# Window attention with GroupNorm: a softmax reciprocal as exp(-ln), and head sums, normalisation and layouts moved between engines

### What is the reference?

```python
# x: (8, 128, 224, 224) float32; windows of 7x7, N = 49 tokens; 4 heads of 32 channels
v = groupnorm(x, 32 groups, eps=1e-5)
q, k, v = split(einsum('bcxy,oc->boxy', windows(v), w_qkv))
scores = einsum('bnhd,bmhd->bnmh', q, k) * 32**-0.5
attn = softmax(scores, axis=-1)              # over the 4 heads
out = einsum('bnmh,bmhd->bnhd', attn, v)
result = x + einsum('bchw,oc->bohw', unwindow(out), w_proj)
```

### Which lines change?

The exponentials and their sums are stored with the four heads side by side (`expd` becomes [pair, head]); the subtraction on VectorE reads PSUM with the heads' stride and writes in that order. VectorE sums the heads with one reduction, in the place of the reciprocal. ScalarE takes the logarithm of the sum and the exponential of its negative, with one table set loaded at the start. GpSimd no longer adds heads; it normalises the unit's pixels for the values (before: ScalarE), and its attention multiply reads exponentials in order and writes `att` with the heads' stride. On TensorE the waits for the second query and key copies become one, and the waits for free scores and for normalised pixels stand ahead of the attention. ScalarE's order in an iteration changes, and so does the order of the last units.

```diff
-        expd = sb("expd", [P, EXPS, NH, PN])
+        expd = sb("expd", [P, EXPS, PN, NH])
...
-            def sum_halves(u):
...
-                pool.tensor_tensor(half[:, :, :], a[:, 0:2, :], a[:, 2:4, :],
-                                   ALU.add).then_inc(s_half, 1)
...
-            def sum_heads(u):
...
-                pool.tensor_tensor(den[:, u % 2, :], half[:, 0, :], half[:, 1, :],
-                                   ALU.add).then_inc(s_den, 1)
+            def normalise(u):
+
+                pool.wait_ge(s_v_ps, 2 * (LEAD_V + u - RING + 1))
+                pool.tensor_scalar(unit_tokens(u), by_window(unit_pixels(u)), coef[:, 0:1], coef[:, 1:2],
+                                   ALU.mult, ALU.add).then_inc(s_xn, 1)
...
-                pool.tensor_tensor(att[:, u % RING, :, :], expd[:, u % EXPS, :, :],
-                                   rden[:, u % 2, :].unsqueeze(1).broadcast_to([P, NH, PN]),
+                pool.tensor_tensor(att[:, u % RING, :, :].rearrange("p h n -> p n h"),
+                                   expd[:, u % EXPS, :, :],
+                                   rden[:, u % EXPS, :].unsqueeze(2).broadcast_to([P, PN, NH]),
                                    ALU.mult).then_inc(s_last if u == TAIL + 1 else s_att, 1)
...
-            steps([(sum_halves, -2), (sum_heads, -2), (next_low_part, 1), (normalise_attention, -3)])
+            steps([(normalise_attention, -3), (normalise, -1), (next_low_part, 2)])
...
+            act.preload_act_table_set("natural_log_exp_and_others")
...
-            def normalise(u):
-                loaded(u)
-
-                act.wait_ge(s_v_ps, 2 * (LEAD + u - RING + 1))
-                act.activation(unit_tokens(u), by_window(unit_pixels(u)), ACT.Identity,
-                               scale=coef[:, 0:1], bias=coef[:, 1:2]).then_inc(s_xn, 1)
...
+            def log_of_denominator(u):
+                act.wait_ge(s_den, u + 1)
+                act.activation(den[:, u % 2, :], den[:, u % 2, :], ACT.Ln).then_inc(s_ln, 1)
+
+            def reciprocal(u):
+                act.wait_ge(s_ln, u + 1)
+
+                need(act, s_o_ps, LEAD + u - EXPS + 1 if u >= EXPS else 0)
+                act.activation(rden[:, u % EXPS, :], den[:, u % 2, :], ACT.Exp,
+                               scale=-1.0).then_inc(s_r, 1)
...
-                   (normalise, -2), (copy_attended, -4), (next_high_part, 2), (exp, -1),
-                   (copy_first_v, -2), (copy_second_v, -2)], NUNIT - 1)
...
+                   (next_high_part, 2), (copy_attended, -4), (exp, -1), (log_of_denominator, -2),
+                   (copy_first_v, -2), (copy_second_v, -2), (reciprocal, -2)])
...
-                pe.wait_ge(s_q_copied[1], 1).then_inc(s_q_copied[1], -1)
-                pe.wait_ge(s_k_copied[1], 1).then_inc(s_k_copied[1], -1)
-                pe.wait_ge(s_free, 1).then_inc(s_free, -1)
+                pe.wait_ge(s_second, 2).then_inc(s_second, -2)
...
                 second_q(t)
                 second_k(t)
+                pe.wait_ge(s_free, 1).then_inc(s_free, -1)
+                pe.wait_ge(s_xn, 1).then_inc(s_xn, -1)
                 with pe.If(turn >= ATTEND_FROM):
                     attend(t - 4)
                 scores(t)
...
                 dve.tensor_tensor(expd[:, u % EXPS, :, :],
-                                  smax[:, :].unsqueeze(1).broadcast_to([P, NH, PN]),
-                                  ps_s[:, :, 0:PN], ALU.subtract).then_inc(s_sub, 1)
+                                  smax[:, :].unsqueeze(2).broadcast_to([P, PN, NH]),
+                                  ps_s[:, :, 0:PN].rearrange("p h n -> p n h"),
+                                  ALU.subtract).then_inc(s_sub, 1)
...
-            def reciprocal(u):
-
-                dve.wait_ge(s_den, u + 1)
-                dve.reciprocal(rden[:, u % 2, :], den[:, u % 2, :]).then_inc(s_r, 1)
+            def sum_of_heads(u):
+                dve.wait_ge(s_e, u + 1)
+
+                need(dve, s_r, u - 1)
+                dve.tensor_reduce(den[:, u % 2, :], expd[:, u % EXPS, :, :], AX.X,
+                                  ALU.add).then_inc(s_den, 1)
...
-            steps([(add_first_residual, -5), (add_second_residual, -5), (reciprocal, -2),
+            steps([(add_first_residual, -5), (add_second_residual, -5), (sum_of_heads, -2),
                    (low_of_attended, -4), (max_of_heads, 0), (subtract_max, 0)])
```

More of the change, by code:

```diff
@@ L57, in window_attention_groupnorm_kernel @@
     TAIL = NUNIT - 4
-    LEAD_P = (LEAD + 2, LEAD + 1)
-    VALUES_FROM, ATTEND_FROM = 1, 2
+    LEAD_P = (LEAD, LEAD + 1)
+    LEAD_V = LEAD + 2
+    ATTEND_FROM = 2
     ctx = ExitStack()
@@ L104, in window_attention_groupnorm_kernel @@
         values = sb("values", [P, RING, PAIRS, C])
-        expd = sb("expd", [P, EXPS, NH, PN])
+        expd = sb("expd", [P, EXPS, PN, NH])
         att = sb("att", [P, RING, NH, PN])
         smax = sb("smax", [P, PN])
-        half = sb("half", [P, 2, PN])
         den = sb("den", [P, 2, PN])
-        rden = sb("rden", [P, 2, PN])
+        rden = sb("rden", [P, EXPS, PN])
         att_high = sb("att_out_high", [P, 2, PAIRS, 2, N], FP32R)
@@ L150, in window_attention_groupnorm_kernel @@
         s_e = sem("exp_ready")
-        s_half = sem("half_sums_ready")
         s_den = sem("denominator_ready")
+        s_ln = sem("denominator_log_ready")
         s_r = sem("reciprocal_ready")
@@ L160, in window_attention_groupnorm_kernel @@
         s_xn = sem("unit_normalised")
-        s_k_copied = [sem(f"octet{o}_k_copied") for o in range(2)]
-        s_q_copied = [sem(f"octet{o}_q_copied") for o in range(2)]
+        s_k_copied = sem("octet0_k_copied")
+        s_second = sem("octet1_q_and_k_copied")
+        s_q_copied = sem("octet0_q_copied")
         s_v_copied = [sem(f"octet{o}_v_copied") for o in range(2)]
@@ L296, in _ @@
             pool.wait_ge(s_cp, COEF_STEPS).then_inc(s_shift, 1)
-            def sum_halves(u):
-                a = expd[:, u % EXPS, :, :]
-                pool.wait_ge(s_e, u + 1)
-                need(pool, s_den, u)
-                pool.tensor_tensor(half[:, :, :], a[:, 0:2, :], a[:, 2:4, :],
-                                   ALU.add).then_inc(s_half, 1)
-            def sum_heads(u):
-                pool.wait_ge(s_half, u + 1)
-                need(pool, s_r, u - 1)
-                pool.tensor_tensor(den[:, u % 2, :], half[:, 0, :], half[:, 1, :],
-                                   ALU.add).then_inc(s_den, 1)
+            def normalise(u):
+                pool.wait_ge(s_v_ps, 2 * (LEAD_V + u - RING + 1))
+                pool.tensor_scalar(unit_tokens(u), by_window(unit_pixels(u)), coef[:, 0:1], coef[:, 1:2],
+                                   ALU.mult, ALU.add).then_inc(s_xn, 1)
             def normalise_attention(u):
@@ L323, in next_low_part @@
                     low_part(u)
-            steps([(sum_halves, -2), (sum_heads, -2), (next_low_part, 1), (normalise_attention, -3)])
+            steps([(normalise_attention, -3), (normalise, -1), (next_low_part, 2)])
             normalise_attention(NUNIT - 3)
[L327 to L330, removed]
+            normalise(NUNIT - 1)
             normalise_attention(NUNIT - 2)
@@ L381, in copy_v @@
             def copy_v(u, o, ps, copied):
-                act.wait_ge(s_v_ps, 2 * (LEAD + u) + o + 1)
+                act.wait_ge(s_v_ps, 2 * (LEAD_V + u) + o + 1)
                 act.wait_ge(s_o_ps, LEAD + u - RING + 1)
@@ L389, in copy_first_k @@
             def copy_first_k(u):
-                copy_k(u, 0, ps_even, s_k_copied[0])
+                copy_k(u, 0, ps_even, s_k_copied)
             def copy_first_q(u):
-                copy_q(u, 0, ps_odd, s_q_copied[0])
+                copy_q(u, 0, ps_odd, s_q_copied)
             def copy_second_q(u):
-                copy_q(u, 1, ps_even, s_q_copied[1])
+                copy_q(u, 1, ps_even, s_second)
             def copy_first_v(u):
@@ L404, in copy_second_k @@
             def copy_second_k(u):
-                copy_k(u, 1, ps_odd, s_k_copied[1])
+                copy_k(u, 1, ps_odd, s_second)
             def exp(u):
@@ L422, in _ @@
             steps([(copy_first_k, 0), (copy_first_q, 0), (copy_second_q, 0), (copy_second_k, 0),
-                   (normalise, -2), (copy_attended, -4), (next_high_part, 2), (exp, -1),
-                   (copy_first_v, -2), (copy_second_v, -2)], NUNIT - 1)
[L425 to L434, removed]
+                   (next_high_part, 2), (copy_attended, -4), (exp, -1), (log_of_denominator, -2),
+                   (copy_first_v, -2), (copy_second_v, -2), (reciprocal, -2)])
             exp(NUNIT - 1)
-            copy_attended(NUNIT - 4)
-            normalise(NUNIT - 1)
+            copy_attended(TAIL)
             copy_first_v(NUNIT - 2)
+            log_of_denominator(NUNIT - 2)
             copy_second_v(NUNIT - 2)
-            copy_attended(NUNIT - 3)
+            reciprocal(NUNIT - 2)
+            log_of_denominator(NUNIT - 1)
```

(44 more changed lines are left out.)

### Where does the old version spend its time?

One profiled execution on the slowest core, in us unless ns is written; L12 is line 12 of the kernel. 1 busy time (PEld: TensorE's weight loads), 2 busy tenths in 40 slices (PEclk: granted clock), 3 DMA queues, 4 the chain that ended last, 5 costly groups with the idle time before them and its releaser, 6 DMA issues. The chain is left out here.

```text
span 640.6 us, 42151 instructions; the slowest of 8 cores (637.5 to 640.6 us)
## 1 busy us (share of the span) xinstructions
PE 568.5 (89%) x19201; PEld 521.6 (81%) x19201; DVE 575.8 (90%) x524; ACT 460.5 (72%) x643; POOL 537.6 (84%) x277
## 2 busy tenths in 40 slices
PE   0754277999999999999999999999999999999997
PEld 0544146899999998999999999999999999999985
DVE  2878875899999999999999999999999999999986
ACT  0001005888888888888888888888888888888882
POOL 9002003899999999999999999999999999999993
PEclk9977587999999999999999999999999999999999
DMA  8999920001222222222222222211111111100013
GB/s 238 331 325 329 330 76 1 1 1 50 100 101 100 100 101 101 100 101 101 100 100 101 101 100 101 100 51 51 51 50 50 51 50 50 50 39 36 38 71 121
DMA packets 13276, 64.85 MB, mean 101 GB/s; under 512 B 1472, under 2 KB 3392, under 8 KB 13248
## 3 DMA queue, kind: packets, MB, share of 16 engines
q1 hardware_dynamic: 13248, 64.56, 29.2%
HBM read 38.86 MB, written 25.69 MB: 101 GB/s over the span
## 5 line engine op out<-in xcount | busy, mean ns | idle before, releaser
L317 POOL TENSOR_TENSOR att<-expd,rden 128x1568 f32<-128x1568 f32 x63 | 223.3, 3545 | 0.0
L735 DVE RECIPROCAL rden<-den 128x392 f32<-128x392 f32 x64 | 166.6, 2603 | 12.4 <-POOL den L310 6.3
L283 POOL TENSOR_TENSOR xn_low<-pixels,xn_high 128x784 fp32r<-128x784 f32 x64 | 119.1, 1862 | 41.0 <-ACT xn_high L343 41.0
L303 POOL TENSOR_TENSOR half<-expd 128x784 f32<-128x784 f32 x64 | 121.1, 1893 | 8.9 <-ACT expd L410 8.7
L720 DVE TENSOR_REDUCE smax<-ps_scores 128x392 f32<-128x1568 f32 x64 | 113.8, 1778 | 10.8 <-PE ps_scores L529 10.8
L529 PE MATMUL ps_scores<-queries,keys 32*64 32x49 f32 x8448 | 103.5, 232 | 22.4 <-issue 10.5
L529 PEld LDWEIGHTS ps_scores<-queries,keys 32*64 32x64 f32 x8448 | 96.8, 133 | 30.8 <-issue 30.8
L727 DVE TENSOR_TENSOR expd<-smax,ps_scores 128x1568 f32<-128x1568 f32 x64 | 114.4, 1787 | 2.2
L539 PEld LDWEIGHTS ps_out<-att,values 49*32 49x32 f32 x7936 | 78.5, 105 | 24.8 <-issue 24.8
L410 ACT ACTIVATE expd<-expd 128x1568 f32<-128x1568 f32 x64 | 96.2, 1504 | 0.8 <-DVE expd L727 0.8
L539 PE MATMUL ps_out<-att,values 49*32 49x49 f32 x7936 | 85.4, 213 | 6.4 <-issue 3.7
(11 more groups left out here) (81 smaller groups left out, 974.4 us busy)
## 6 DMA issues: line engine op xcount, KB each, us to landing
pixels<-x SPq DMA_DIRECT2D x47, 784.0 KB, 18.9
out<-pixels SPq DMA_DIRECT2D x30, 784.0 KB, 4.0
out<-pixels SPq DMA_DIRECT2D x8, 196.0 KB, 2.0
pixels<-x SPq DMA_DIRECT2D x4, 196.0 KB, 21.5
w_qkv<-w_qkv_t SPq DMA_DIRECT2D x1, 192.0 KB, 8.3
w_proj<-w_proj_t SPq DMA_DIRECT2D x1, 64.0 KB, 8.4
group<-group_mean SPq DMA_DIRECT2D x1, 64.0 KB, 9.3
```

Of the source, the lines that this page charges most:

```text
L283: pool.tensor_tensor(xn_low[:, u % RING, :], unit_pixels(u), plain(xn_high[:, u % RING, :]), ALU.subtract).then_inc(s_low, 1)
L303: pool.tensor_tensor(half[:, :, :], a[:, 0:2, :], a[:, 2:4, :], ALU.add).then_inc(s_half, 1)
L317: pool.tensor_tensor(att[:, u % RING, :, :], expd[:, u % EXPS, :, :], rden[:, u % 2, :].unsqueeze(1).broadcast_to([P, NH, PN]), ALU.mult). ...
L735: dve.reciprocal(rden[:, u % 2, :], den[:, u % 2, :]).then_inc(s_r, 1)
```

### How fast was the old version?

| what | before |
|---|---|
| time, median of 3 runs (lowest to highest) | 641.92 us (641.84 to 643.15) |
| profiled execution: its time, its span | 642.45 us, 640.6 us |
| one unit in the steady stretch (reciprocals start at 357.74 and 366.00) | 8.26 us |
| VectorE maximum over heads L720, and subtraction L727 | 1.78 and 1.79 us a unit |
| GpSimd low part of the input L283, 784 elements from two inputs | 1.86 us |
| ScalarE normalisation L364, 784 elements | 1.05 us |
| ScalarE copy of keys L378, 392 elements | 0.59 us |
| ScalarE exponential L410, 1568 elements | 1.50 us |

### What did the forecast say?

The prediction took TensorE's 8.07 us of work and a ring of about 8.09 us to bound each unit. It forecast 0.15 us over 62 units, 9 us, plus 2 us in the last units: 631 us, range 621 to 640.

### Did it help?

New time over old: 0.9886, so faster.

The kernel after takes 635.85 us, the median of four runs (634.58, 635.19, 636.50 and 684.98 us). Runs in which the cores of one die ran at a lower granted clock, as the last of these at 0.81 to 0.82, are left out of every comparison. The other three have a median of 635.19 us, and their ratio to the kernel before, measured beside it at 642.51 us, is 0.9886, with a 95% interval of 0.9861 to 0.9911: about 1.1% faster, some 7 us. The profiled execution of 634.58 us has a span of 632.8 us, against 640.6 us.

What follows compares the result with a forecast made beforehand.

Steps and rivals of the forecast that it cites:

- the steady gain: Steady stretch: most freed time lies off the path, so 0.15 us a unit over 62 units, 9 us.
- the last units: End of the kernel, where reciprocals and sums stand in line: 2 us more gained.
- its bound of 7.27 us: GpSimd, per unit: multiply, subtraction and normalisation need at most 3.55 + 1.86 + 1.86 us.
- the forecast 7.1 and 7.2 us: Per unit: VectorE falls from 7.96 to about 7.1 us; ScalarE stays near 7.2 us.
- The ring: Per unit: attend, high copy, low part, maximum, subtraction, residuals, next attend; about 8.09 us after the change.
- the hold of the reciprocal: In the ring: low part waits for the reciprocal's end on VectorE; without that some 0.17 us a unit goes.
- 8.07 us of work: TensorE, per unit: its busy work, 0.977 x 8.26 us, left as a limit beside the ring.
- The rival: GpSimd's multiply doubled by scattered writes: 10.8 us a unit, kernel about 800 us; chance of slower by over 0.2%: 0.08.

Runs made afterwards that it cites:

- the multiply turned round: Kernel after, with VectorE's one attention multiply (last unit) reading exponentials with the heads' stride and writing in order: 634.88 us, ratio to before 0.9911.

### Why was the prediction right in sum and in part wrong in its reasons?

**Main cause: GpSimd's full queue, and behind it TensorE's waits.** A unit went from 8.28 to 8.10 us, and the gain lies there. Four runs share it out. With GpSimd's subtraction for the low part of the input halved in the kernel before, and nothing else, the unit took 8.19 us and the kernel 0.9930 of before. With TensorE's three waits ahead of the scores made one there and one ahead of the attention, and nothing else, it stayed at 8.28 us (ratio 1.0013). With both, and the reciprocal still on VectorE, it took 8.11 us (ratio 0.9833, 629.9 us). With the kernel after but the old waits, it took 8.19 us (639.1 and 640.6 us). So GpSimd, busy 99.1% of each unit, set the pace before. With it relieved the old waits hold the unit at 8.19 us: with them in the kernel after, the attention starts 0.21 us behind VectorE's residuals, and with the new ones 0.15 us. The new waits gave the remaining 0.09 us. From attention to scores TensorE needs 0.21 us less (1.51 and 1.30 us, for 1.37 us of matmuls), but the wait for free scores now stands ahead of the attention and takes back some 0.1 us there (0.29 and 0.39 us from the last matmul before the attention, with GpSimd relieved). The new waits were worth nothing until GpSimd had room.

**The direction, the range and the size of the steady gain held.** Forecast were 631 us in a range of 621 to 640, with 0.15 us a unit over 62 units, 9 us, and 2 us in the last units; from the first to the last maximum 9.2 us were gained, and the kernel took 635.19 us against 642.51. That the 9 us fit so well is in part luck: 59 units gained 10.3 us, 0.175 each, and the first four lost 1.1, which was not forecast and whose cause no run shows. GpSimd's relief was foreseen, and even larger than its bound of 7.27 us: 3.13 + 1.02 + 1.87 = 6.02 us. VectorE and ScalarE ended near the forecast 7.1 and 7.2 us (0.888 and 0.886 of 8.10 us, 7.2 each). The ring of attention, copy, low part, maximum, subtraction, residuals and next attention was forecast at 8.09 us and is closed at 8.10.

**The step that failed first: the hold of the reciprocal.** The prediction said that 0.17 us would go because the low part no longer waits for the reciprocal's end (368.60 against 368.27 for the copy's). The hold was real, but it was read as VectorE's own limit. The reciprocal was late because its denominator came late from GpSimd, as two more lines of the same unit show:

```profile
364.83 1.04 DVE L740 TENSOR_TENSOR pixels<-ps_out,pixels 128x392 f32<-128x392 f32 x2
...
364.94 1.02 POOL L310 TENSOR_TENSOR den<-half 128x392 f32<-128x392 f32 x1
```

VectorE's residuals end at 365.87, the denominator at 365.96, and the reciprocal starts at 366.00. With GpSimd's low part halved it starts at 353.81, right behind the residuals. With GpSimd relieved and the reciprocal left in place it ended at 356.40, with the copy's end at 356.37, and with the waits merged too the unit was 8.11 us at 97.8% busy VectorE. Taking 2.60 us off VectorE and putting 1.78 us on it added nothing to the pace.

**A term that was left out: TensorE's waits.** The prediction took TensorE as 8.07 us of work that the change does not touch. The change touches it: with the old waits put back in the kernel after, the unit was 8.19 us, and half of the steady gain was gone. The busy share leaves out what TensorE spends on waits between two groups; the distance from the start of one group to the start of the next holds it (1.51 us before, 1.30 after).

**The step that failed in sign: the last units.** Forecast was 2 us less, because reciprocals and sums stand in line there; measured are 2.2 us more from the last maximum to the end (23.0 and 25.2 us), on the eight cores 22.7 to 23.3 before and 24.0 to 25.4 after. The shorter chain is real: VectorE's last multiply starts 13.4 us behind the last maximum before (631.06 - 617.65) and 9.7 after (617.28 - 607.58). Two things take it back. First, this multiply takes 4.44 us instead of 1.79, and the residuals of the unit whose scores banks the last attentions need were moved behind it, so those attentions start 15.2 us behind the last maximum instead of 14.3. Second, TensorE idles 1.91 us ahead of them, and on the core shown its granted clock fell. The windows view of the kernel after has the length, the busy time of TensorE, its weight loads, VectorE, ScalarE and GpSimd, the granted clock, the DMA share and the DMA's GB/s:

```profile
619.00:622.70 3.70, 1.88 (x10) 0.97 (x8) 3.59 (x3) 0.90 (x2) 0.03 (x1) 1.00 0.00 0
622.70:626.00 3.30, 3.11 (x257) 2.91 (x257) 1.04 (x2) 0.83 (x1) 0.00 (x0) 0.74 0.67 243
626.00:629.00 3.00, 3.00 (x11) 1.81 (x8) 1.13 (x2) 0.83 (x1) 0.00 (x0) 0.72 0.00 0
```

Before, the clock was 1.00 to the end. The last attentions took 3.27 us instead of 2.85, and the projection behind them 2.41 instead of 1.58. Cores that kept the full clock end 24.0 us behind the last maximum, those that lost it 25.2 to 25.4: 1.0 us went with the order and the slow multiply, 1.2 to 1.4 us with the clock. The idle time goes with the fall but does not settle it: in the four kernels with the new end it was 1.5 to 2.2 us, and 20 of their 32 cores fell, one after 1.60 us, while another kept its clock after 2.19. In the four with the old end it was 0.2 to 0.5 us, and none of 32 cores fell. That moving the residuals back ahead of the multiply would regain time is argued from the traces; no run did it.

**The rival did not come about.** The prediction's way to a slower kernel was that scattered writes double GpSimd's multiply, for some 800 us; it took 3.13 us, less than the 3.55 in order.

**What stays open.** At 8.10 us the ring has no gap and TensorE is 99.3% busy; no run separates the two. At 8.19 us, with GpSimd alone relieved, the ring had no gap either, as the high copy stood behind ScalarE's normalisation; that merged waits alone remove this too makes TensorE the cause, but ScalarE was not relieved by itself. And the run with GpSimd and TensorE relieved and the reciprocal kept stands 0.5% better against before than the kernel after, though the units are as long; the end, 23.1 us instead of 24.0 to 25.4, explains 1 to 2 us of those 3.4. The first maxima also lie earlier there, at 96.5 to 99.2 us on the eight cores instead of 98.4 to 100.2; no run says why, and the rest isn't settled.

### What carries over to other kernels?

When several engines are 96 to 99% busy, an idle gap on one of them can be the lateness of another: ask who was late before naming the limit, and relieve one engine at a time, since a relief behind the fullest queue shows as nothing (a ratio of 1.0013) and still counts once that queue has room (0.09 us a unit). Count the waits between groups of short matmuls as TensorE's time. An operation that moves or changes layout in the last units needs its own look: here a slower multiply ahead of the residuals, an idle TensorE and its lower clock took back 2.2 of the 10 us that were gained until then.

### What did the runs show of the hardware?

- VectorE's multiply of two SBUF operands beside GpSimd's multiply: 4.44 and 4.54 us, ending 2.69 and 2.79 us behind GpSimd's end; with GpSimd idle 2.84 us. Maxima, subtractions and residuals, which read PSUM, and the sum over heads with its one input in SBUF kept their times beside GpSimd (1.78, 1.79, 0.56 and 1.78 us). The Trainium skill, "SBUF — State Buffer", section "Who interferes with whom", states that a VectorE instruction with two SBUF inputs contends with a GpSimd instruction that reads SBUF, and that the one that comes second is blocked; the trace agrees, with the 4.44 us beside and 2.84 us alone.
- The new layout, with the heads' stride of 1,568 bytes on the written side and four neighbours sharing one factor, took VectorE's multiply from 1.79 to 2.84 us, but GpSimd's from 3.55 down to 3.13 us. Which of its two parts made the one slower and the other faster was not tried.
- Three satisfied waits between attention and scores instead of one made that distance 1.51 to 1.55 us instead of 1.30 us, about 0.1 us for each wait. The price depends on the place: with and without the wait for normalised pixels, scores to values is 1.46 and 1.47 us.
- TensorE at a granted clock of 1.00 idled 1.5 to 2.2 us ahead of the last attentions, and on 20 of 32 cores the clock then fell. On the slowest cores the windows of about 3 us that follow show 0.74 in the kernel after, and 0.64 and then 0.50 with the multiply turned round. 0.50 is the lower level of 1.2 GHz; 0.74 reads as a mean of both levels. The Trainium skill, "TensorE: Matmul & The Clock Gate", section "What's actually happening", gives these two levels of 1.2 and 2.4 GHz. Core 4 of the kernel after kept 1.00 after 1.67 us of idle time and did its last attentions in 2.85 us.
